# Slot 0 of the second CIN layer as a split product, through PSUM, in every second tile

**Profile.** The page is one execution under the profiler, slowest core; times in us unless marked ns, Lnnn a source line. Parts: engine busy times, 40 slices in busy tenths (PEclk is TensorE's granted clock), DMA queues, the critical chain, the costliest instruction groups (busy, mean ns, idle before and its releaser), DMA issues.

```text
span 1042.3 us, 16824 instructions
## 1 busy us (share of the span) xinstructions
PE 1003.1 (96%) x3582; PEld 676.2 (65%) x3582; DVE 931.4 (89%) x755; ACT 910.2 (87%) x2642; POOL 893.5 (86%) x514
## 2 busy tenths in 40 slices
PE   3589999999999999999999999999999999999998
PEld 2255766766676676667666666766666676667673
DVE  4489999999999999999999999999999999999870
ACT  2469999999999999999999999999999999999872
POOL 5098999999999999999999999999999999987880
PEclk8699999999999999999999999999999999999999
DMA  7898998787889888788987878898887889887610
GB/s 222 234 323 305 317 320 301 270 280 266 290 300 318 293 279 284 263 286 298 319 293 282 276 258 297 300 321 299 273 286 256 294 293 321 300 290 252 192 45 1
DMA packets 101715, 283.96 MB, mean 272 GB/s; under 512 B 16497, under 2 KB 33649, under 8 KB 85186
## 3 DMA queue, kind: packets, MB, share of 16 engines
q1 hardware_dynamic: 96642, 279.53, 77.9%
q0 software_dynamic: 4096, 4.20, 2.0%
q10 hardware_dynamic: 960, 0.03, 0.1%
HBM read 241.77 MB, written 8.39 MB: 240 GB/s over the span
## 4 chain that ended last, share of the span: by engine, by line
PE 90%; POOL 2%; DMA 2%; DVE 2%; issue 2%; SPq 1%; ACT 1%; POOLq 0%; ACTq 0%; DVEq 0%
PE out L655 58%; PE out L616 19%; PE out L633 10%; POOL z_lo L346 2%; PE out L622 1%; SPq L250 1%; DMA s<-x_dram 1%; PE f L677 1%; DVE z L532 1%; DMA z4p<-x_dram 0%; ACT junk L415 0%; DMA emb<-in_tables,idx 0%; POOL emb L326 0%; SPq L235 0%; DVE z L545 0%
## 5 line engine op out<-in xcount | busy, mean ns | idle before, releaser
L346 POOL TENSOR_TENSOR z_lo<-z,z_hi 128x1024 fp32r<-128x1024 f32 x320 | 760.5, 2405 | 87.3 <-ACT z_hi L427 86.3
L532 DVE TENSOR_TENSOR z<-s,f 128x2048 f32<-128x2048 f32 (+1 forms) x192 | 369.9, 1926 | 1.0
L427 ACT ACTIVATE z_hi<-z 128x2048 fp32r<-128x2048 f32 (+1 forms) x192 | 318.9, 1661 | 47.9 <-DVE z L532 47.6
L655 PE MATMUL out<-z_hi,w_hi 128*128 128x512 f32 x896 | 356.1, 397 | 3.3 <-POOL z_lo L346 3.3
L655 PE MATMUL out<-z_lo,w_hi 128*128 128x512 f32 x896 | 354.5, 396 | 0.0
L655 PE MATMUL out<-z_hi,w_lo 128*128 128x512 f32 x896 | 354.2, 395 | 0.0
L616 PE MATMUL out<-z,w0x 128*128 128x512 f32 x512 | 237.2, 607 | 19.7 <-ACT junk L408 12.6
L655 PEld LDWEIGHTS out<-z_hi,w_hi 128*128 128x128 f32 x896 | 168.6, 188 | 58.1 <-issue 15.3
L655 PEld LDWEIGHTS out<-z_hi,w_lo 128*128 128x128 f32 x896 | 168.5, 188 | 41.2 <-issue 0.7
L655 PEld LDWEIGHTS out<-z_lo,w_hi 128*128 128x128 f32 x896 | 168.4, 188 | 40.7
L545 DVE TENSOR_TENSOR z<-s,f 128x1024 f32<-128x1024 f32 x128 | 154.1, 1219 | 39.3 <-PE out L616 26.9
(11 more groups left out here) (67 smaller groups left out, 449.9 us busy)
## 6 DMA issues: line engine op xcount, KB each, us to landing
s<-x_dram SPq DMA_DIRECT2D x128, 1024.0 KB, 8.1
s<-x_dram SPq DMA_DIRECT2D x128, 512.0 KB, 5.9
hid<-hid SPq DMA_DIRECT2D x128, 256.0 KB, 6.1
x<-x_dram SPq DMA_DIRECT2D x64, 256.0 KB, 4.1
x_dram<-emb SPq DMA_DIRECT2D x64, 128.0 KB, 5.9
x4p<-x_dram SPq DMA_DIRECT2D x128, 64.0 KB
z4p<-x_dram SPq DMA_DIRECT2D x128, 64.0 KB
emb<-in_tables,idx_now POOLq DMA_INDIRECT x120, 5.5
```

What stands on the lines that cost most here:

```text
L346: nc.gpsimd.tensor_tensor(z1_lo[:, s, :, :], z1[:, k, :, :], z1_hi[:, s, :, :].bitcast(F32), ALU.subtract).then_inc(lo_pool_done, 1)
L427: nc.scalar.activation(z1_hi[:, a:a + n, :, :], z1[:, k:k + n, :, :], ACT.Copy).then_inc(hi_pool_done, 1)
L532: nc.vector.tensor_tensor(dst, s1[:, mt % 2, j:j + n, :].unsqueeze(2).broadcast_to([P, n, 2, N]), f1[:, :, :].unsqueeze(1).broadcast_to([P ...
L655: last = nc.tensor.matmul(out1[:, model % 2, :], w[:, s, h, :], z[:, s, h, :], start=False, stop=(j == C1 - 1 and h == 1 and n == 2))
```

**Timings so far.**

- median of 3 runs: 1045.38 us (1043.53 to 1046.03)
- profiled execution: 1044.16 us, span 1042.3 us
- granted TensorE clock, mean: 0.987
- busy: TensorE, VectorE, ScalarE, GpSimd: 96%, 89%, 87%, 86%
- DMA: 283.96 MB, 272 GB/s mean
- chain that ended last: TensorE 90% of the span

**Computes.**

```python
e = jnp.stack([tbl_0[ids[:, 0]], ..., tbl_31[ids[:, 31]]], axis=1)      # 512 x 32 x 64

def _cin_layer(h, x0, W, b):
    bsz, H, d = h.shape
    M = x0.shape[1]
    z = jnp.einsum('bhd,bmd->bhmd', h, x0).reshape(bsz, H * M, d)
    out = jnp.einsum('bcd,oc->bod', z, W) + b[None, :, None]
    return jax.nn.relu(out)

out0 = _cin_layer(inputs, inputs, W0, b0)        # W0: 128 x 1024
next_hidden = out0[:, :64, :]
direct0 = out0[:, 64:, :]
direct1 = _cin_layer(next_hidden, inputs, W1, b1)  # W1: 128 x 2048
z = jnp.sum(jnp.concatenate([direct0, direct1], axis=1), axis=-1)
...
h = jnp.concatenate([z, dense_ctx], axis=1)
h = jnp.maximum(h @ W_top1 + b_top1, 0.0)
h = jnp.maximum(h @ W_top2 + b_top2, 0.0)
y = h @ W_top3
```

**Patch.** In the odd tiles slot 0 of layer 1 is treated as slots 3 and 6 are: VectorE writes its product into `zv`, ScalarE copies it out rounded (`high_first`, between `hidden` and `sums0`), VectorE subtracts (`low_first`) before slot 3's product is written into `zv`, and TensorE takes six fp32r passes instead of the fp32 product. In the even tiles slot 0 stays in fp32. The split weights get a row for slot 0, made once at the start.

```diff
@@ -387,8 +388,9 @@
             for j in range(C1):
                 act.wait_ge(transposed, 3 + j // 2)
                 src = w_of(j).rearrange("p (c n) -> p c n", n=P)
-                dst = w1x[:, j, :, :] if j < NE else w1_hi[:, j - NE, :, :]
-                nc.scalar.activation(dst, src, ACT.Copy).then_inc(w_hi_done, 1)
+                if j < NE:
+                    nc.scalar.activation(w1x[:, j, :, :], src, ACT.Copy).then_inc(w_hi_done, 1)
+                nc.scalar.activation(w1_hi[:, j, :, :], src, ACT.Copy).then_inc(w_hi_done, 1)
             act.wait_ge(b_in, 16 * 3)
 
             def fixed1(t, model):
@@ -418,7 +420,7 @@
 
             def high(t, model, g):
                 kind, slots = GROUPS[g]
-                a, n = slots[0] - NE, len(slots)
+                a, n = slots[0], len(slots)
                 act.wait_ge(mult1_done, GN * t + g + 1)
                 if model > 0:
                     act.wait_ge(prod1_done, C1 * (t - 1) + slots[-1] + 1)
@@ -427,6 +429,13 @@
                     nc.scalar.activation(z1_hi[:, a:a + n, :, :], z1[:, k:k + n, :, :], ACT.Copy).then_inc(hi_pool_done, 1)
                 else:
                     nc.scalar.activation(z1_hi[:, a, :, :], zv[:, :, :], ACT.Copy).then_inc(hi_vec_done, 1)
+
+            def high_first(t, model):
+
+                act.wait_ge(mult1_done, GN * t + 1)
+                if model > 1:
+                    act.wait_ge(prod1_done, C1 * (t - 2) + 1)
+                nc.scalar.activation(z1_hi[:, 0, :, :], zv[:, :, :], ACT.Copy).then_inc(hi_first_done, 2)
 
             def body(i, model):
                 t, mt = i - LAG, model - LAG
@@ -439,6 +448,9 @@
                     fixed4(i)
                 if 1 <= model <= TILES:
                     hidden(i - 1, model - 1)
+                if mt >= 0 and mt % 2 == 1:
+                    high_first(t, mt)
+                if 1 <= model <= TILES:
                     sums0(i - 1)
                 if model < TILES and model % 2 == 0:
                     act.wait_ge(mult4_done, i + 2)
@@ -500,10 +512,10 @@
                     last = nc.vector.tensor_tensor(w04s[:, v, h, v, :, 1], ws[:, :], ws_hi[:, :].bitcast(F32), ALU.subtract)
             last.then_inc(w0s_done, 1)
 
-            for j in range(NE, C1):
-                dve.wait_ge(w_hi_done, 4 + j // 2 * 2)
+            for j in range(C1):
+                dve.wait_ge(w_hi_done, 2 + NE + j // 2 * 2 + 2)
                 src = w_of(j).rearrange("p (c n) -> p c n", n=P)
-                nc.vector.tensor_tensor(w1_lo[:, j - NE, :, :], src, w1_hi[:, j - NE, :, :].bitcast(F32),
+                nc.vector.tensor_tensor(w1_lo[:, j, :, :], src, w1_hi[:, j, :, :].bitcast(F32),
                                         ALU.subtract).then_inc(w_lo_done, 1)
             dve.wait_ge(dense_t_done, 1)
             dve.wait_ge(zeroed, 2)
@@ -511,14 +523,22 @@
 
             def low(t, v):
                 dve.wait_ge(hi_vec_done, NV * t + v + 1)
-                a = VEC_SLOTS[v] - NE
+                a = VEC_SLOTS[v]
                 nc.vector.tensor_tensor(z1_lo[:, a, :, :], zv[:, :, :], z1_hi[:, a, :, :].bitcast(F32),
                                         ALU.subtract).then_inc(lo_vec_done, 1)
+
+            def low_first(t):
+                dve.wait_ge(hi_first_done, t + 1)
+                nc.vector.tensor_tensor(z1_lo[:, 0, :, :], zv[:, :, :], z1_hi[:, 0, :, :].bitcast(F32),
+                                        ALU.subtract).then_inc(lo_first_done, 2)
 
             def mult1(t, mt, g):
                 kind, slots = GROUPS[g]
                 j, n = slots[0], len(slots)
-                if kind == "exact":
+                if kind == "exact" and mt % 2 == 1:
+                    dve.wait_ge(lo_vec_done, NV * t)
+                    dst = zv[:, :, :].unsqueeze(1)
+                elif kind == "exact":
                     dst = z1x[:, j:j + 1, :, :]
                     if mt > 0:
                         dve.wait_ge(prod1_done, C1 * (t - 1) + j + 1)
@@ -567,7 +587,10 @@
                 mult1(t, mt, 1)
                 if first_of_pair:
                     low0()
-                if mt > 0:
+                if mt % 2 == 1:
+                    low_first(t)
+                    dve.wait_ge(lo_first_done, t + 1)
+                elif mt > 0:
                     dve.wait_ge(lo_vec_done, NV * t)
                 mult1(t, mt, 2)
                 dve.wait_ge(s1_in[mt % 2][1], landed(t, mt, 2, S1S))
@@ -621,12 +644,25 @@
                 pe.wait_ge(lo0_done, i + 2 - model % 2)
                 nc.tensor.matmul(out0[:, :], w04[:, model % 2, :], z04[:, :], start=False, stop=True).then_inc(prod0_done, 1)
 
-            def exact1(t, model):
+            def split(t, model, j, stop):
+                for h in range(2):
+                    passes = [(w1_hi, z1_hi), (w1_lo, z1_hi), (w1_hi, z1_lo)]
+                    for n, (w, z) in enumerate(passes):
+                        last = nc.tensor.matmul(out1[:, model % 2, :], w[:, j, h, :], z[:, j, h, :],
+                                                start=(j == 0 and h == 0 and n == 0), stop=(stop and h == 1 and n == 2))
+                last.then_inc(prod1_done, 1)
+
+            def first1(t, model):
+
                 if model == 0:
-                    pe.wait_ge(w_hi_done, 2 + C1)
-                    pe.wait_ge(w_lo_done, NS)
+                    pe.wait_ge(w_hi_done, 2 + C1 + NE)
+                    pe.wait_ge(w_lo_done, C1)
                 if model > 1:
                     pe.wait_ge(sum1_done, t - 1)
+                if model % 2 == 1:
+                    pe.wait_ge(lo_first_done, t + 1)
+                    split(t, model, 0, False)
+                    return
                 for j in range(NE):
                     pe.wait_ge(mult1_done, GN * t + j + 1)
                     for h in range(2):
@@ -642,25 +678,19 @@
 
             def split1(t, model):
                 for j in range(NE, C1):
-                    s = j - NE
                     if model == TILES - 1 and j == C1 - 1:
                         top_of_zA()
                     if j in VEC_SLOTS:
                         pe.wait_ge(lo_vec_done, NV * t + VEC_SLOTS.index(j) + 1)
                     else:
                         pe.wait_ge(lo_pool_done, NP * t + POOL_SLOTS.index(j) + 1)
-                    for h in range(2):
-                        passes = [(w1_hi, z1_hi), (w1_lo, z1_hi), (w1_hi, z1_lo)]
-                        for n, (w, z) in enumerate(passes):
-                            last = nc.tensor.matmul(out1[:, model % 2, :], w[:, s, h, :], z[:, s, h, :], start=False,
-                                                    stop=(j == C1 - 1 and h == 1 and n == 2))
-                    last.then_inc(prod1_done, 1)
+                    split(t, model, j, j == C1 - 1)
 
             def body(i, model):
                 if model < TILES:
                     pairs0(i, model)
                 if model >= LAG:
-                    exact1(i - LAG, model - LAG)
+                    first1(i - LAG, model - LAG)
                 if model < TILES:
                     rest0(i, model)
                 if model >= LAG:
```

More of the change, by code:

```diff
@@ L37 @@
 NP, NV, NG = len(POOL_SLOTS), len(VEC_SLOTS), len(POOL_GROUPS)
-NS = C1 - NE
 def dlrm_tower(nc, dense, ids, offsets, table, Wt1, bt1, Wt2, bt2, Wt3, W0, b0, W1, b1, eye, out):
@@ L75, in dlrm_tower @@
         w1x = sb("w1x", [P, NE, 2, P])
-        w1_hi = sb("w1_hi", [P, NS, 2, P], F32R)
-        w1_lo = sb("w1_lo", [P, NS, 2, P], F32R)
+        w1_hi = sb("w1_hi", [P, C1, 2, P], F32R)
+        w1_lo = sb("w1_lo", [P, C1, 2, P], F32R)
         ws = sb("ws", [P, F // 2])
@@ L93, in dlrm_tower @@
         z1 = sb("z1", [P, NP, 2, N])
-        z1_hi = sb("z1_hi", [P, NS, 2, N], F32R)
-        z1_lo = sb("z1_lo", [P, NS, 2, N], F32R)
+        z1_hi = sb("z1_hi", [P, C1, 2, N], F32R)
+        z1_lo = sb("z1_lo", [P, C1, 2, N], F32R)
         junk = sb("junk", [P, 2, TB, D])
@@ L164, in dlrm_tower @@
         hi_vec_done = sem("hi_vec_done")
+        hi_first_done = sem("hi_first_done")
         lo0_done = sem("lo0_done")
@@ L167, in dlrm_tower @@
         lo_vec_done = sem("lo_vec_done")
+        lo_first_done = sem("lo_first_done")
         prod0_done = sem("prod0_done")
@@ L342, in low @@
                 def low(k):
-                    s = POOL_SLOTS[k] - NE
+                    s = POOL_SLOTS[k]
                     g = [n for n in range(NG) if POOL_SLOTS[k] in GROUPS[POOL_GROUPS[n]][1]][0]
```

**After the run.** The edit cost 1.4% of the run time.

| | before | after |
|---|---|---|
| median | 1045.7 us (1043.53 to 1047.77, 4 runs) | 1060.26 us (1058.79 to 1063.67, 4 runs) |
| ratio | | 1.0144, interval 1.011 to 1.0178 |
| profiled execution: time and span | 1044.16, 1042.3 us | 1063.67, 1061.8 us |
| a pair of tiles in mid-kernel | 30.38 us | 30.84 us |

The kernel became 1.4% slower. A pair of tiles is one odd and one even tile; its time is read from the starts of one ScalarE instruction that occurs once in two tiles (the copy of the factor for layer 0's last chunk): 165.58 to 955.38 us for 26 pairs before, 171.58 to 942.44 us for 25 after. 0.46 us times 32 pairs is 14.7 us, all of the loss.

What follows compares the result with a forecast made beforehand. TensorE was taken to set the end: 32 x 0.32 = 10.2 us off its chain turns 1045.4 into 1035.2 us, and about 2 us of new TensorE waits were allowed; 1037 us predicted, range 1034 to 1043.

Steps and rivals of the forecast that it cites:

- ScalarE's addition is mostly absorbed: ScalarE, odd tiles: the copy of about 1 us falls mostly into the 0.69 us it waits for VectorE right behind.
- The slower case named: VectorE's pair of tiles, stretched some 0.5 us by copy and subtraction between two multiplies, becomes the bound: about 1055 us; slower 0.06.
- The lead: VectorE runs about 10 us ahead of TensorE on layer 0's product; shorter on the last split slots through ScalarE and GpSimd.
- new TensorE waits late in the run: TensorE, late in the run: about 2 us allowed for the shorter lead on the last split slots.
- TensorE's gain: Slot 0 of layer 1 in 32 of 64 tiles: 1.72 us becomes 1.40 us, 10.2 us off TensorE's chain.
- the lag of up to 0.3 us a pair: VectorE, if it cannot keep up with the shorter pair of tiles: up to about 0.3 us a pair, some 9 us by the end.

**Why the prediction was wrong.**

It said 1037 us (1034 to 1043), faster with a chance of 0.83; the change made the kernel slower, from 1045.7 to 1060.26 us.

**Main cause: the new copy stands ahead of ScalarE's eight row sums, and that closes a ring between VectorE and ScalarE which is longer than TensorE's list.** ScalarE comes to the copy 1.7 us before VectorE has made slot 0's product, waits, and only then does the row sums (2.4 us), which depend on none of this. Behind them stands all that VectorE waits for: the copies of slots 1, 2 and 3, then the copy of layer 1's factor for the next tile and the rounded copy of layer 0's last chunk. In the kernel before, the row sums ran while VectorE made slots 0, 1 and 2 (516.22 to 518.67 us); now they can't start before the copy of slot 0 is done.

The ring adds up in the timelines of the kernel after. From the copy's start at 527.81 us ScalarE works without a gap to the end of the rounded copy of the last chunk at 545.92. VectorE's subtraction that needs this copy starts at 546.02, and from there VectorE works without a gap to slot 0's multiply of the next odd tile, which ends at 558.48; ScalarE's copy starts at 558.64. That is 18.21 us to VectorE's start and 12.62 us back to the copy, together 30.83 us a pair of tiles (one odd, one even), against TensorE's 30.06 (the 30.38 of before less the 0.32 that the six passes save), and 30.84 is what was measured. That VectorE really waits at 546.02 shows in all 18 pairs between 300 and 900 us: it starts 0.10 to 0.11 us after ScalarE's copy ends, and with the new copy moved behind five row sums 0.68 us or more after it. The wait that stands out, 0.41 us at slot 3's subtraction (534.83), isn't the hand-over that decides: behind it VectorE waits for ScalarE twice more, at 541.87 and 546.02, some 0.2 us in all, so the ring by way of slot 3 alone would be that much shorter.

The runs show it as cause: with the copy behind one row sum the kernel took 1051.21 us, 9 us less for 32 times 0.29 us, and behind five 1038.18 us. Without the copy, VectorE's subtraction left in, it took 1038.4 us; without the subtraction, the copy left in, 1060.88 us.

**The step that failed: that ScalarE's addition is mostly absorbed.** The prediction set the 1 us copy against a wait of 0.69 us that ScalarE had behind that place. What was added is not 1.03 us but 2.70, the copy and the 1.67 us of waiting in front of it. The two starts were there to compare in the trace before:

```profile
515.51 0.68 ACT L404 ACTIVATE hid<-out,b_sb 64x512 f32<-64x512 f32 x1 [0.45 <-PE out L622]
516.22 0.31 ACT L408 ACTIVATE junk<-out,b_sb 64x64 f32<-64x64 f32 x1
...
515.83 1.21 DVE L532 TENSOR_TENSOR z1x<-s,f 128x1024 f32<-128x1024 f32 x1
516.96 2.28 DVE L532 TENSOR_TENSOR z<-s,f 128x2048 f32<-128x2048 f32 x1
```

ScalarE ended the hidden layer's copy at 516.19 us and began the row sums, and slot 0's product, then for SBUF, ended at 517.04: a wait of 0.85 us for a copy put between them, half of the one that came. That the row sums behind the copy would be held up, and who waits behind them, was not followed. Where the addition was kept out of the way, with the copy behind five row sums, the time was 1038.18 us, inside the range that was forecast, though only 5 us below the kernel before on the same chip, where 8 had been forecast.

**The risk was put on the wrong engine.** The slower case named was VectorE's chained multiply, copy and subtraction, at 1055 us. The mechanism of a chain through the copy is near to what happened, but slower had a chance of 0.06, and it was priced by VectorE's own load. That load did not count: taking the subtraction away gave VectorE 1.25 us of idle time in every odd tile and the kernel nothing. That 1055 us lies near the measured 1060.26 us is luck.

**The lead was read in the wrong place.** The prediction let VectorE fall behind for the whole run against a lead of 10 us on layer 0's product, and allowed 2 us of new TensorE waits late in the run for the shorter lead on the last split slots. TensorE stands still where the lead is smallest, at the remainders that come through ScalarE and GpSimd, and from the start: in the kernel after, its weight loads wait for GpSimd between 80 and 300 us 8 times, 7.4 us in all, and between 520 and 740 us 7 times, 6.7 us.

**TensorE's gain was right as a list, and late in paying.** The six passes took 1.39 us for 1.72. With the copy out of the way a pair fell from 30.38 to 30.10 us, 9 us over 32 pairs. The medians gained 5 us (1043.48 to 1038.18, same chip), and the interval of the ratio says 2 to 6. Of the difference, 2.07 us is a wait of TensorE for row sums of layer 1 at the last odd tile, which the kernel before has not; the rest was not traced. With the copy moved and slot 0 in fp32 again the kernel took 1044.43 us, so the gain is TensorE's.

**My first explanation fell too.** I took the 30.35 us of a pair that VectorE's rows filled in the kernel after for its own work, and expected 1045 us with the copy moved. With the copy moved VectorE's list takes 30.10 us: some rows that followed closely on one another were waits of 0.1 us for ScalarE. For instance the subtraction for layer 0's last chunk started 2.41 us after the multiply ahead of it (543.61 to 546.02) in the change as made and 2.31 us after (528.74 to 531.05) with the copy moved. At 30.10 us VectorE and TensorE (30.06) are nearly level. The trace of the kernel with the copy moved points to VectorE as the pace: between 300 and 900 us the view of waits has none of VectorE, while in each pair one matmul of TensorE starts 0.25 to 0.34 us after the one ahead of it in place of 0.23 (515.01 to 515.34 in one), where TensorE's weight load waits for GpSimd. So the lag of up to 0.3 us a pair that the prediction feared for VectorE came to about 0.04.

**What to carry to other kernels.**

When an instruction is put into the list of an in-order engine, compare when the engine gets there with when its operand is made, and follow what stands behind it: work that depends on nothing still open belongs ahead of the wait. Add up rings that cross engines (one engine's list up to the hand-over, the other's from there to what the first waits for) beside each engine's own list; here a ring of 30.84 us decided, while every engine's own list was 30.1 us or less. An engine whose records fill 97% of the time in mid-kernel (VectorE here, 60.1 of 61.7 us) may still not be the pace: take a piece of its work away and see whether it turns into waiting.

**What the runs showed of the hardware.**

In these traces a VectorE instruction can start before the one ahead of it is recorded as ended, but not if it waits for that one's result: after a subtraction recorded as 1.22 us long the next multiply started after 1.14 us where it needed nothing of it (525.88 to 527.02 with the copy moved), and after 1.25 us where it waited (529.75 to 531.00 in the change as made). The Trainium skill, "Perfetto Trace Analysis" ("DVE / Act Engine Instruction"), puts the profiled end at the acknowledged write and lets the next instruction begin its reads earlier; the trace agrees, with 0.11 us. The Trainium skill, "Perfetto Trace Analysis" ("Identifying the Most-Contended Engine"), would have the engine with the highest occupancy optimized first. Of VectorE and ScalarE that is VectorE here, 91% against 88%, and the runs disagree: its load could be cut by 1.25 us a pair for nothing, while moving a ScalarE instruction, with no load changed, gained 22 us.
